# Output products of the first attention moved into the merge, GpSimd beside ScalarE for the normed rows, and the second experts begun before the recurrence's last group is finished

**Trace summary.** How to read it: one execution, slowest core, us unless ns; L and a number is a source line. 1 busy time by engine, 2 the same in 40 slices (tenths; PEclk the granted TensorE clock), 3 DMA queues, 4 the chain that set the end, 5 groups by cost and what they waited for, 6 DMA issues and landing times.

```text
span 1004.5 us, 20656 instructions
## 1 busy us (share of the span) xinstructions
PE 865.9 (86%) x5592; PEld 787.5 (78%) x5592; DVE 674.8 (67%) x1791; ACT 494.9 (49%) x1115; POOL 526.4 (52%) x516
## 2 busy tenths in 40 slices
PE   5998995999996397899999999978999999999900
PEld 4878884989996396788888888867899999999900
DVE  7767784445553878899999999993444444444456
ACT  5568643767774472144444443533344443443456
POOL 2336462445555001488888888752454554454545
PEclk9989997999999556899999999997999999999955
DMA  7921015677773401011111111117767776776578
GB/s 196 400 90 41 25 62 149 198 203 204 215 214 91 165 1 43 20 48 52 48 53 48 50 48 40 38 38 208 207 201 213 216 207 211 211 211 201 147 214 298
DMA packets 153080, 138.68 MB, mean 138 GB/s; under 512 B 14382, under 2 KB 125708, under 8 KB 151756
## 3 DMA queue, kind: packets, MB, share of 16 engines
q1 hardware_dynamic: 139852, 110.94, 37.0%
q0 software_dynamic: 13184, 27.22, 7.9%
HBM read 90.80 MB, written 43.11 MB: 133 GB/s over the span
## 4 chain that ended last, share of the span: by engine, by line
PE 57%; DVE 18%; issue 8%; ACT 6%; DMA 5%; POOL 3%; SPq 1%; DVEq 1%; POOLq 0%; ACTq 0%; PEldq 0%
PE PS L655 18%; PE PS L665 18%; PE PS L705 5%; PE PS L726 3%; DVE ARENA L1595 3%; DMA ybuf<-ARENA,DST 2%; PE PS L557 2%; PE PS L646 2%; POOL disp L458 2%; DMA ARENA<-ybuf 2%; DVE XN L1636 2%; PE PS L727 2%; ACT XN_ROWS L797 2%; DVE B L1611 1%; DVE WA L1657 1%
## 5 line engine op out<-in xcount | busy, mean ns | idle before, releaser
L404 POOL DMA_INDIRECT ybuf<-ARENA,DST x220 | 211.3, 960 | 241.5 <-DVE ARENA L1520 128.7
L934 ACT ACTIVATE ARENA<-PS,ARENA 128x256 f32<-128x256 f32 x440 | 172.2, 474 | 168.7 <-PE PS L655 141.1
L665 PEld LDWEIGHTS PS<-XN,ARENA 128*128 128x128 f32 x1760 | 213.7, 192 | 5.6
L655 PE MATMUL PS<-ARENA,XN 128*128 128x256 f32 x880 | 213.3, 386 | 4.5 <-DVE ARENA L1492 1.8
L665 PE MATMUL PS<-XN,ARENA 128*128 128x128 f32 x1760 | 214.2, 275 | 0.0
L655 PEld LDWEIGHTS PS<-ARENA,XN 128*128 128x128 f32 x880 | 161.7, 194 | 24.4 <-issue 4.9
L726 PE MATMUL PS<-XN,TOEP 128*128 128x256 f32 x512 | 153.4, 381 | 1.5 <-POOL XN L1843 1.5
L1852 POOL DMA_INDIRECT disp<-XN_ROWS,POS x128 | 128.5, 1004 | 38.5 <-issue 38.5
L1843 POOL TENSOR_TENSOR XN<-ARENA 128x1024 f32<-128x1024 f32 x48 | 92.2, 1950 | 87.8 <-ACT ARENA L1003 87.1
L727 PEld LDWEIGHTS PS<-XN,TOEP 128*128 128x128 f32 x512 | 97.5, 190 | 13.0
L458 POOL DMA_INDIRECT disp<-XN_ROWS,POS x64 | 63.6, 994 | 83.0 <-DVE POS L1182 66.1
(11 more groups left out here) (231 smaller groups left out, 1377.5 us busy)
## 6 DMA issues: line engine op xcount, KB each, us to landing
XN<-in_L_ffn_w SPq DMA_DIRECT2D x142, 256.0 KB
XN<-in_L_ffn_W SPq DMA_DIRECT2D x78, 256.0 KB
ARENA<-disp SPq DMA_DIRECT2D x110, 130.0 KB, 2.5
disp<-XN SPq DMA_DIRECT2D x10, 1040.0 KB, 16.1
ARENA<-ybuf SPq DMA_DIRECT2D x32, 256.0 KB, 4.7
X<-in_L_attn_x SPq DMA_DIRECT2D x16, 256.0 KB, 4.0
ARENA<-ybuf SPq DMA_DIRECT2D x8, 512.0 KB, 5.1
ARENA<-XN_ROWS SPq DMA_DIRECT2D x16, 256.0 KB, 2.7
```

What stands on the lines that cost most here:

```text
L404: pool.indirect_dma_start(out=ybuf, out_offset=bass.IndirectOffsetOnAxis(ap=DST[:, q, h:h + 1], axis=0), in_=F_Y[q % 2][:, h, :], in_offse ...
L655: last = pe.matmul(PS[:, 2 + 2 * par + c // 2, (c % 2) * SLOT:(c % 2 + 1) * SLOT], F_W1[q][:, c * P:(c + 1) * P], F_X[par], start=True, st ...
L665: last = pe.matmul(PS[:, 6 + par, h * D:(h + 1) * D], F_H[par][:, c, h * P:(h + 1) * P], F_W2[q][:, c, :], start=(c == 0), stop=(c == FC - 1))
L934: last = nc.scalar.activation(F_H[par][:, c, :], PS[:, 2 + 2 * par + c // 2, (c % 2) * SLOT:(c % 2 + 1) * SLOT], func, bias=F_PAR[par][:, ...
```

**Starting point.**

| what | value |
|---|---|
| median of 3 runs | 1002.49 us (999.78 to 1006.09) |
| the profiled execution's own time, and its span | 1006.24 us, 1004.5 us |
| busy share of the span: PE, PEld, DVE, ACT, POOL | 86%, 78%, 67%, 49%, 52% |
| mean granted TensorE clock | 0.918 of full speed |
| attention, one group: 4 transposes of the output back (L586), 4 products with Wo (L592) | 0.44 us, 0.90 us |
| attention, one group: the two feature functions from PSUM (L1358, L1361) | 0.60 us each |
| attention, one group: keys' and values' products (L557), queries' product (L559) | 1.73 us, 0.86 us |
| merge, one pair: 8 normed rows (L797), copy of the transposes (L805), both on ACT | 3.2 us, 0.91 us |
| merge, one pair on DVE: gate (L1214), add (L1218), 8 moments (L1224) | 1.13, 1.09 to 1.24, 1.65 us |
| merge, one pair on PE at clock 0.50: 8 transposes (L487) | 1.97 us |
| recurrence's last group: transposes (L738), products with w_o (L746) | 1.13 us, 2.09 us |
| experts, per tile: transposes, hidden, result (L646, L655, L665) | 0.22, 1.73, 1.78 us |

**Reference program.**

```python
xn = _layernorm(x)                                   # 8192 tokens x 128
# layer 0: linear attention within each sequence of 256 tokens, 16 heads of 8
Qf, Kf = elu(xn @ Wq) + 1, elu(xn @ Wk) + 1
num = Qf @ (Kf^T V);  den = Qf @ sum(Kf) + 1e-6
s = (num / den) @ Wo
g = silu(experts0(xn))       # each token through 1 of 8 experts, 128 -> 512 -> 128, relu
x = x + s * g                                        # "the merge" of the kernel
xn = _layernorm(x)
# layer 1: a recurrence over the 256 tokens of a sequence, group norm, gate, @ w_o
s = recurrence(xn)
g = silu(experts1(xn))       # each token through 2 of 8 experts, gelu
x = x + s * g
```

**Change tried.** It has three parts. In the attention stage each group's output is no longer transposed and multiplied with Wo: VectorE's division writes straight into S, ScalarE makes a Relu of the keys beside the exponential, VectorE makes the keys' function from these two in one instruction, the queries' product alternates between two PSUM banks, and the order of each engine's loop is shifted (the division comes one pass later, the projection of the next group after the sums of this one). In the merge, TensorE transposes the outputs and multiplies them with Wo, four pairs before the loop and the rest within it; the products of three pairs are copied back to S, the others are read by the gate from PSUM. GpSimd makes 4 of the 8 normed rows of each pair. At the recurrence's end the third barrier is gone, the expert rows are loaded before the weights, and the last group's normalising, transposes, gate and products stand between the first tiles of the second experts.

```diff
...
+YM = 6
...
+Q_BANKS = (1, 7)
...
+        t9 = carve(begin=WB * HALVES * ROW + 2 * HALVES + 2 * SLOT)
+        M_OT = [t9(PT, P) for _ in range(2)]
+        M_Y = [t9(PT, D) for _ in range(YM)]
+        M_T = [M_T0, t9(PT, P)]
+        M_AHEAD = 3
+        M_S = PS[:, 4:6, :].rearrange("p b (j d) -> p (b j) d", d=D)
...
+                if i >= YM:
+                    sp.wait_ge(CB[0].x_made, i - YM + 1)
+                sp.dma_start(M_Y[i % YM], rows[:, i, :, :]).then_inc(got[i % YB], 16)
...
+            def turn_out(i):
+                pe.wait_ge(AT.ot_kept, i)
+                for j in range(PT):
+                    last = pe.transpose(PS[:, 2 + j // GT, j % GT * P:(j % GT + 1) * P], S[:, i * PT + j, :], IDENT[:])
+                last.then_inc(AT.o_turned, 1)
+            def out_weights(i):
+                pe.wait_ge(AT.ot_kept, i + 1)
+                if i <= M_AHEAD:
+                    pe.wait_ge(s_ahead, i)
+                else:
+                    pe.wait_ge(CB[0].post_steps, i)
+                for j in range(PT):
+                    last = pe.matmul(M_S[:, j, :], M_OT[i % 2][:, j, :], WA[:, 3, :], start=True, stop=True)
...
-                    pe.wait_ge(s.xt_made, i - 1)
+                pe.wait_ge(s.xp_made, i + 1)
+                pe.wait_ge(s.xt_made, i)
                 for j in range(PT):
-                    last = pe.transpose(PS[:, 2 * (i % 2) + j // GT, j % GT * P:(j % GT + 1) * P],
-                                        XN[:, i * PT + j, :], IDENT[:])
+                    last = pe.transpose(PS[:, j // GT, j % GT * P:(j % GT + 1) * P], XN[:, i * PT + j, :], IDENT[:])
...
                 last.then_inc(s.logits_made, 1)
-            turn(0)
-            for i in range(1, PAIRS):
-                turn(i)
-                logits(i - 1)
+            turn_out(0)
+            for i in range(M_AHEAD + 1):
+                turn_out(i + 1)
+                out_weights(i)
+            for i in range(PAIRS):
+                if i >= M_AHEAD and i + 1 < PAIRS:
+                    out_weights(i + 1)
+                if i >= 1:
+                    turn(i - 1)
+                if 1 <= i < PAIRS - M_AHEAD - 1:
+                    turn_out(i + M_AHEAD + 1)
+                if i >= 2:
+                    logits(i - 2)
+            turn(PAIRS - 1)
+            logits(PAIRS - 2)
             logits(PAIRS - 1)
...
-                pe.wait_ge(AT.phi_made, g)
                 pe.wait_ge(AT.v_made, g)
...
-                          start=True, stop=True).then_inc(AT.qkv_made, 1)
+                    last = pe.matmul(PS[:, 2 + j // 2, (j % 2) * 2 * D:(j % 2 + 1) * 2 * D], xt[:, j, :],
+                                     WA[:, 1:3, :].rearrange("p a d -> p (a d)"), start=True, stop=True)
+                last.then_inc(AT.kv_made, 1)
+                if g >= 2:
+                    pe.wait_ge(AT.phi_made, g - 1)
+                pe.matmul(PS[:, Q_BANKS[g % 2], :], WA[:, 0, :], xt.rearrange("p a b -> p (a b)"),
+                          start=True, stop=True).then_inc(AT.q_made, 1)
...
-                pe.wait_ge(AT.phi_made, g + 1)
+                pe.wait_ge(AT.phik_made, g + 1)
                 pe.wait_ge(AT.v_made, g + 1)
                 pe.wait_ge(AT.masked, g)
...
                 last.then_inc(AT.num_made, 1)
...
-                last.then_inc(AT.o_turned, 1)
-
...
-                last.then_inc(AT.s_made, 1)
-
             def body(g):
                 par = g % 2
-                if g + 1 < G:
-                    project(g + 1)
                 if g == 0:
                     pe.wait_ge(N0.lg_kept, LEAD)
...
-                if g > 0:
-                    turn_back(g - 1)
                 if g + LEAD < G:
                     turn(g + LEAD)
...
                     totals()
+                if g + 1 < G:
+                    project(g + 1)
                 apply(g, par)
-                if g > 0:
-                    final(g - 1)
                 if g + LEAD < G:
...
-            turn_back(G - 1)
-            final(G - 1)
...
                 result(t - 1, (q - 1) % WB, use + (q - 1) // WB)
+            if la:
+                pe.wait_ge(RW.g_kept, G)
             turn(0, 0, 0)
             turn(1, 1, 0)
+            if la:
+                pe.wait_ge(RW.s_kept, CREDIT + G - 1)
             hidden(0, 0, 0)
-            tile_rounds(pe, 1, n - 1, body)
+            if la:
+                last_turn()
+                turn(2, 2, 0)
+                hidden(1, 1, 0)
+                last_final()
...
+            def last_turn():
+                pe.wait_ge(RW.yn_made, G)
+                for j in range(GT):
+                    last = pe.transpose(PS[:, 7, j * P:(j + 1) * P], R_YN[:, j, :], IDENT[:])
+                last.then_inc(RW.yt_made, 1)
+            def last_final():
+                pe.wait_ge(RW.yg_made, G)
+                for j in range(GT):
+                    last = pe.matmul(PS[:, 7, j * D:(j + 1) * D], R_YG[:, j * P:(j + 1) * P], WT[:, 4, :],
+                                     start=True, stop=True)
+                last.then_inc(RW.s_made, 1)
...
             final(G - 2)
-            turn_back(G - 1)
-            final(G - 1)
...
                 act.wait_ge(s.rs_made, i + 1)
-                for j in range(PT):
...
+                if i >= 2:
+                    act.wait_ge(AT.s_made, i - 1)
+                nc.scalar.activation(M_OT[i % 2].rearrange("p (b a) c -> p b (a c)", b=2), PS[:, 2:4, :], ACT.Copy
+                                     ).then_inc(AT.ot_kept, 1)
+            for i in range(M_AHEAD + 1):
+                keep_out(i)
             root(0)
             for i in range(1, PAIRS):
                 apply(i - 1)
+                root(i)
+                if i + M_AHEAD < PAIRS:
+                    keep_out(i + M_AHEAD)
                 if i >= 2:
                     keep(i - 2)
-                root(i)
             apply(PAIRS - 1)
...
-            def exps(g, par):
-                act.wait_ge(AT.qkv_made, g + 1)
+            def keys(g, par):
+                act.wait_ge(AT.kv_made, g + 1)
+                act.wait_ge(AT.phik_made, g)
                 kv = PS[:, 2:4, :].rearrange("p b (j c d) -> p (b j) c d", c=2, d=D)
-                nc.scalar.activation(A_E, kv[:, :, 0, :], ACT.Exp).then_inc(AT.ek_made, 1)
+                nc.scalar.activation(A_E, kv[:, :, 0, :], ACT.Exp)
+                nc.scalar.activation(A_R, kv[:, :, 0, :], ACT.Relu).then_inc(AT.rk_made, 1)
                 nc.scalar.activation(A_VA[par][:, :, 0:D], kv[:, :, 1, :], ACT.Copy).then_inc(AT.v_made, 1)
-                nc.scalar.activation(A_E2.rearrange("p a b -> p (a b)"), PS[:, 1, :], ACT.Exp
+            def queries(g, par):
...
             def body(g):
-                if g + 1 < G:
-                    exps(g + 1, (g + 1) % 2)
-                if g > 0:
-                    keep_out(g - 1)
                 if g + LEAD < G:
                     keep_turned(g + LEAD)
-                if g > 0:
-                    keep_s(g - 1)
+                if g + 1 < G:
+                    keys(g + 1, (g + 1) % 2)
+                    queries(g + 1, (g + 1) % 2)
                 if g + LEAD + 1 < G:
                     normalize(g + LEAD + 1)
...
-                tile_rounds(act, 0, TILES[la], lambda t, q, use: hidden(t, q))
+                hidden(0, 0)
+                last_affine()
+                hidden(1, 1)
+                last_keep()
...
+            def ahead(i):
+                v.wait_ge(AT.s_made, i + 1)
+                v.tensor_copy(pair(S, i), M_S).then_inc(s_ahead, 1)
             def gate(i):
                 v.wait_ge(got[i % YB], 16 * (i // YB + 1))
-                v.tensor_tensor(M_Y[i], M_Y[i], pair(S, i), ALU.mult).then_inc(b.post_steps, 1)
+                if i < M_AHEAD:
+                    v.wait_ge(s_ahead, i + 1)
+                else:
+                    v.wait_ge(AT.s_made, i + 1)
+                v.tensor_tensor(M_Y[i % YM], M_Y[i % YM], pair(S, i) if i < M_AHEAD else M_S, ALU.mult
+                                ).then_inc(b.post_steps, 1)
...
                 v.wait_ge(s.logits_made, i + 1)
-                v.tensor_tensor(pair(LG, i), PS[:, 4 + i % 2, 0:PT * E].rearrange("p (t e) -> p t e", e=E),
+                v.tensor_tensor(pair(LG, i), PS[:, 6 + i % 2, 0:PT * E].rearrange("p (t e) -> p t e", e=E),
                                 GB[:].unsqueeze(1).to_broadcast([P, PT, E]), ALU.add).then_inc(s.lg_kept, 1)
+            for i in range(M_AHEAD):
...
             stats, variances, scales, choose, count, slots, begins, tiles = dve_norm(v)
...
+                v.wait_ge(AT.rk_made, g + 1)
+                v.scalar_tensor_tensor(out=A_KF[par], in0=A_E, scalar=1.0, in1=A_R, op0=ALU.min, op1=ALU.add
+                                       ).then_inc(AT.phik_made, 1)
+            def phi_queries(g, par):
                 v.wait_ge(AT.eq_made, g + 1)
-                v.tensor_scalar(A_E2, A_E2, 1.0, None, ALU.min).then_inc(AT.phi_steps, kp.one())
```

(145 more changed lines are left out.)

41 lines of the change are left out of this document (11 added, 30 removed).

**After the run.** Change in run time: +0.68%.

The changed kernel took 1010.65 us (median of 13 runs, 1007.04 to 1018.87), the kernel before 1006.09 us in the same comparison (13 runs, 999.78 to 1009.87). The ratio is 1.0068, with a 95% interval of 1.0047 to 1.0089: slower by about 0.7%, where 974 us had been forecast. The profiled execution took 1010.0 us, its span is 1008.2 us, against 1004.5 us.

The account below looks back on a forecast made before the run. Expert loops, most of the span, stay; attention has TensorE, VectorE and GpSimd close to full, the merge VectorE and TensorE. Gains of 15, 10 and 4 us sum to 29: 1002.5 - 29 = 973.5, said as 974, range 957 to 996.

Parts of the forecast that it names:

- the merge gains 10 us: Merge: passes gain nothing, but a halved tail, faster last normed rows and a recurrence starting at full clock gain 10 us.
- The three copies to S: Merge: copying output products back to S was expected to cost 1 to 2 us.
- the tail: Merge's end: transposes and logits, 3.21 us per pair of logits at the low clock, were to take half the time.
- the clock would stay high: Merge: TensorE's clock was expected to stay high because it has work while the first expert rows come back.
- strongest way to the other side: Merge at clock 0.50 throughout, 10.5 us per pair, ending 17 us later; attention gains only 5: about 1011 us; no separate chance.
- attention gains 15 us: Attention stage: passes fall from 8.5 to about 7.2 us, so the seventh pair's slots come some 15 us earlier.
- The exit gains 4 us: Recurrence's end: with rows and weights loaded under the last group, first hidden products start near 680 instead of 684.95 us.

**Why the prediction was wrong.**

**The main cause.** The change moved the output products (the attention's outputs times Wo) into the merge, and in ScalarE's loop it put one copy further back: the copy of the transposed normed rows, which TensorE needs before its next transposes and logits. It now stood behind the root (the square root of the layer norm, which waits for VectorE's variances) and behind the copy of the transposed outputs, which waits for TensorE's output products. In an engine's program this order is a wait. ScalarE sat idle for 4.2 and then 6.1 us ahead of the copy of the outputs; normed rows that TensorE had transposed by 339.0 us were copied at 345.4, those transposed by 347.7 at 357.1. So TensorE could begin its next transposes only 2.1 us after its last output products, when both copies were made, then worked for 9.5 and 8.8 us, mostly at clock 0.50, and VectorE's next gate (the multiplication that opens its pass) waited for the output products at the end of that (8.6 us in three waits). Three of the merge's seven passes took 9.8, 11.6 and 11.0 us from gate to gate instead of 6.1, 5.6 and 5.6.

With that copy alone moved back ahead of the root, as it was before the change, the kernel took 995.07 us instead of 1010.65, and the merge 73.9 us instead of 86.0. That is 12.1 of the 18.6 us which the merge had lost, and it turns the change from 0.7% slower to 0.9% faster (ratio to before 0.9914, 0.9893 to 0.9934). The profiled execution of that kernel was the slowest of its four (998.55 us), that of the changed kernel near its median (1010.0), so 12.1 is rather too low. With the copy ahead of the outputs' copy but still behind the root the kernel took 1003.34 us: both waits cost.

The merge in three parts, from the profiled executions (us):

| kernel | last SiLU to first gate | first to last gate | last gate to the recurrence's first load |
|---|---|---|---|
| before | 9.1 | 38.3 | 20.0 |
| changed | 12.3 | 53.1 | 20.6 |
| changed, ScalarE's copy back ahead of the root | 12.3 | 42.2 | 19.3 |
| changed, output products left out | 8.9 | 39.4 | 20.6 |

VectorE's busy time was 46.1 us with either order; its idle time from 322 us to the merge's end fell from 24.9 to 12.9 us when the copy went back. TensorE needed 45.1 us for work that had taken it 52.1, at a mean clock of 0.70 instead of 0.61. So the order costs twice, by the waits and by the low clock that came with them; no run separates the two.

**The step that failed: the merge gains 10 us.** The forecast added up each engine's busy time per pass (VectorE 5.2 us, TensorE 5.2 us at full clock) and took the larger sum for the pass, so that the passes would gain nothing. They lost 14.8 us. It never walked the order of ScalarE's loop in the diff, where root, output copy and copy had changed places. The order does its harm together with the output products: with these left out and the new order kept, the merge took 68.9 us and the kernel 991.65 us. Two smaller terms missed as well. The three copies to S, put at 1 to 2 us, stand with their products ahead of the first gate, which came 12.3 us after the last SiLU instead of 9.1. And the tail, which was to halve, did not: its last transposes and logits took 13.6 us at clock 0.50, as before the change.

**The clock.** The forecast said the clock would stay high because TensorE had work while the first rows came back. It did until 324 us: the output products of four pairs ran at 1.00, then TensorE sat idle for 7.4 us, waiting for the first normed rows, and the clock fell to 0.50. In the loop it came back twice for a few us and fell again; its mean from 322 to 393 us was 0.61. But bridging that first wait with 16 products did not help: in the changed kernel they gave 1012.45 us against 1010.65, and with ScalarE's old order 998.04 us against 995.07. So the first wait did not cause the loss.

The forecast's strongest way to the other side was a clock of 0.50 throughout, 10.5 us of TensorE's work in each of eight pairs and an attention stage that gains only 5 us, with 1011 us as the sum. The measured 1010.65 us is close to it by luck. A low clock was part of the long passes, but there were three and not eight, TensorE was busy for 52.1 of the 71 us from 322 to 393 us and waited for ScalarE in between, and the attention stage had gained three times as much at its last send.

With the old order restored the merge is still 6.5 us longer than before the change. The table splits this: 3.2 us stand ahead of the first gate, 3.9 us in the passes, and 0.7 us are won at the end. The 3.9 come from one pass of 10.3 us instead of 6.1, in which TensorE works without a gap at 0.50; those behind it, at 1.00, take 5.3 to 5.8 us. What a clock of 1.00 would give there no run shows, since none held it throughout.

The Trainium skill, in "TensorE: Matmul & The Clock Gate", section "HAM oscillation — how this bites in real kernels", describes bursts of products between waits, where each wait brings the clock down and the next burst starts slow. The changed merge agrees for its first wait: the clock fell to 0.50 within the idle stretch from 321.5 to 328.9 us, and the transposes behind it ran at 0.50. It agrees in part for the 2.1 us wait that ended at 346.6: the granted clock was 0.92 from 346 to 348 us, and 0.50 from 348 on, in the midst of the burst.

**The step that held, up to its last join: attention gains 15 us.** The last send of normed rows started at 143.8 us instead of 158.1, 14.3 us earlier. The way there was not quite the forecast's. It took the passes from the first to the thirteenth group's mask from 8.5 to 7.2 us each, which is 15.6 us; they went to 7.6 us, which is 11.4. Another 2.2 us came ahead of the first mask, and 0.8 us in the last pair's sends, and neither had been forecast, so part of the agreement is luck. The first hidden product of the experts then came only 11.2 us earlier. Before, the row load followed the last send's landing at once; now it starts at 149.8 us, 3.6 us after a landing near 146.2, because it waits for VectorE's table of tiles, which ended at 148.8. The table stands behind VectorE's last division in both kernels. Before, it ended at 158.4, 2.0 us ahead of the landing; VectorE's end came 9.6 us earlier and the sends 14.3, so the table is now last. These rows show it:

```profile
147.86 0.49 DVE TEF L1265
149.77 0.42 SPq L383
```

**The exit gains 4 us.** Right in size until the first hidden product: 6.3 us from the table of the experts to it instead of 10.3, 3.9 us gained by the marks. 1.2 us of it are given back in the second experts, which now carry the last group's transposes and products (1.3 us had been named; the trace shows 0.9 and 1.0 us, and no run leaves them out), so that 2.7 us stay, and the landing of the weights after the table (4.24 us on the chain) is the new limit.

**The sum.** 12.3 us gained by the end of the first experts, 18.6 lost in the merge, 2.7 gained at the exit and 0.1 lost in the recurrence: the 3.7 us by which the profiled span is longer.

**What to carry to other kernels.**

When a diff reorders an engine's loop, write down for each pass what every instruction waits for and what waits for it, and look for a cycle through two engines; a balance of busy times sees none of it. Here a copy that TensorE waited for belonged ahead of two instructions that waited for the end of other engines' passes. And filling an idle stretch of TensorE to hold its clock bought nothing here, because the clock fell at the next wait.

**What the runs showed of the hardware that had not been expected.**

A fall of the clock costs transposes as well: 8 of them took 1.94 us at clock 0.50 and 1.07 us at 1.00 in the changed kernel. The Trainium skill, in "TensorE: Matmul & The Clock Gate", section "Part 4: PE-mode transpose", says that the full clock does not engage for them; here they ran nearly twice as fast at 1.00, so in this point the measurement decides.

The clock also fell where TensorE was busy without a gap. In the run with 16 added products ahead of the loop and ScalarE's copy moved ahead of the outputs' copy but not of the root, while the output products of the first pairs ran (PE, PEld, DVE, ACT, POOL busy, clock, DMA share, GB/s):

```profile
310.00:312.00 2.00, 2.00 (x15) 2.00 (x14) 0.00 (x0) 1.02 (x1) 1.19 (x2) 0.67 0.10 33
312.00:314.00 2.00, 2.00 (x11) 2.00 (x11) 0.30 (x1) 0.00 (x0) 0.00 (x0) 0.50 0.25 49
```

It was back at 1.00 by 316 us, and the first gate of that merge came 13.7 us after the last SiLU instead of 12.3. The stretch had followed a wait of 2.4 us that ended at 309.4; what set the fall off is open.
